# The combine stage of a routed feed-forward kernel: deeper rings for its inputs, and one load moved to another engine

## What was changed

The rings `got` and `xr1` grow from four slots to eight (`DEEP`) and share one semaphore per slot, which reaches 32 for each tile. SyncE issues four `x2t` loads and eight `xr1` loads, waits for all expert rows, issues eight `got` loads, and then for each tile s: waits for its finished sum, stores it, loads `xr1` and `got` of tile s+8. ScalarE issues the `x2t` load of tile i+4 right behind the copy of `rt` of tile i. `x2t`, `wts`, `acc` and `part` keep their sizes. VectorE and GpSimd compute the same; their slot numbers change, and GpSimd's wait for the residual merges into the wait ahead of L1382.

```diff
-            DEPTH = 4
+            DEPTH, DEEP = 4, 8
-            xr1 = esb("xr1", [P, DEPTH, DIM])
+            xr1 = esb("xr1", [P, DEEP, DIM])
-            got = esb("got", [P, DEPTH, TOPK, DIM])
+            got = esb("got", [P, DEEP, TOPK, DIM])
...
+                def load_residual(i, d):
+                    sp.dma_start(xr1[:, d, :], at(x1_d, i)).then_inc(ld_got[d], 16)
+
+                def load_outputs(i, d):
+                    sp.dma_start(got[:, d, :, :].rearrange("p k d -> p (k d)"), at(yt_t, i)).then_inc(ld_got[d], 16)
+
                 def combine(s, ph):
-                    i, b = s, ph % DEPTH
-                    if live(i, TILES):
-                        if past(i, DEPTH):
-                            sp.wait_ge(rt_psum, i - DEPTH + 1)
-                        sp.dma_start(x2t[:, b, :, :].rearrange("p c t -> p (c t)"), at(xn2t_d, i))\
-                            .then_inc(ld_x2t[b], 16)
...
+                    b, d = ph % 2, ph % DEEP
+                    if live(s, TILES):
+                        sp.wait_ge(sum_done, 3 * (s + 1))
+                        sp.dma_start(at(out_t, s), acc[:, b, 2, :]).then_inc(st_out[ph % DEPTH], 16)
+                    if live(s + DEEP, TILES):
+                        load_residual(s + DEEP, d)
+                        load_outputs(s + DEEP, d)
+                for i in range(DEPTH):
+                    sp.dma_start(x2t[:, i, :, :].rearrange("p c t -> p (c t)"), xn2t_d[i]).then_inc(ld_x2t[i], 16)
+                for i in range(DEEP):
+                    load_residual(i, i)
+                for k in range(RING):
+                    sp.wait_ge(st_y[k], 16 * N // RING)
+                for i in range(DEEP):
+                    load_outputs(i, i)
+                pipeline(sp, DEEP, TILES - DEEP, TILES, DEEP, combine)
...
+                def load_x2t(i, d):
+                    act.dma_start(x2t[:, d, :, :].rearrange("p c t -> p (c t)"), at(xn2t_d, i))\
+                        .then_inc(ld_x2t[d], 16)
...
                         nc.scalar.activation(rt[:, b, :, :].rearrange("p c t -> p (c t)"), rt_ps, ACT.Copy)\
                             .then_inc(rt_done, 1)
-                run_combine(act, combine)
+                        if live(s - 1 + DEPTH, TILES):
+                            load_x2t(s - 1 + DEPTH, (ph - 1) % DEPTH)
+                pipeline(act, 2 * DEPTH, TILES - 2 * DEPTH, TILES + 5, 2 * DEPTH, combine)
...
-                        pool.wait_ge(ld_got[d], landed(i, DEPTH, d))
+                        pool.wait_ge(ld_got[d], landed(i, DEEP, d, 32))
```

More of the change, by code:

```diff
@@ L1156, in build @@
             sy_ps = [bank7[:, 0:DIM], bank6[:, 0:DIM]]
-            ld_x2t, ld_x1, ld_got, st_out = (
-                [esem(f"{n}{k}") for k in range(DEPTH)] for n in ("ld_x2t", "ld_x1", "ld_got", "st_out"))
+            ld_x2t, st_out = ([esem(f"{n}{k}") for k in range(DEPTH)] for n in ("ld_x2t", "st_out"))
+            ld_got = [esem(f"ld_got{k}") for k in range(DEEP)]
             (rt_psum, rt_done, g_psum, u_psum, sg_done, sh_done2, srt_psum, srt_done, sy_psum, sum_done,
@@ L1376, in combine @@
                 def combine(s, ph):
-                    i, b, d = s - 4, ph % 2, ph % DEPTH
+                    i, b, w, d = s - 4, ph % 2, ph % DEPTH, (ph - 4) % DEEP
                     if live(i, TILES):
                         pool.wait_ge(wts_done, i + 1)
-                        pool.wait_ge(ld_got[d], landed(i, DEPTH, d))
+                        pool.wait_ge(ld_got[d], landed(i, DEEP, d, 32))
                         nc.gpsimd.tensor_tensor(scaled[:, b, :, :], got[:, d, 0:2, :],
-                                                wts[:, d, 0:2].unsqueeze(2).broadcast_to([P, 2, DIM]), ALU.mult)\
+                                                wts[:, w, 0:2].unsqueeze(2).broadcast_to([P, 2, DIM]), ALU.mult)\
                             .then_inc(scaled_done, 1)
@@ L1389, in combine @@
                             .then_inc(part_done, 1)
-                        pool.wait_ge(ld_x1[d], landed(i, DEPTH, d))
                         pool.wait_ge(part_done, 2 * i + 1)
@@ L1446, in combine @@
                             nc.vector.scalar_tensor_tensor(
-                                out=acc[:, b, k + 1, :], in0=got[:, d, 2 + k, :], scalar=wts[:, d, 2 + k:3 + k],
+                                out=acc[:, b, k + 1, :], in0=got[:, d, 2 + k, :], scalar=wts[:, w, 2 + k:3 + k],
                                 in1=acc[:, b, k, :], op0=ALU.mult, op1=ALU.add).then_inc(sum_done, 1)
```

## The computation

```
x1  = x + cross_attention(layernorm(x), ctx)          # 16 heads of 16
x2  = layernorm(x1)
w_k, e_k = the 4 largest of softmax(x2 @ gate.T), of 32 experts, scaled to sum 1
out = x1 + shared(x2) + sum over k of w_k * expert[e_k](x2)
shared(x2) = ((silu(x2 @ Rg.T @ Ug.T @ Cg.T) * (x2 @ Ru.T @ Uu.T @ Cu.T)) @ Rd.T) @ Ud.T @ Cd.T
```

## Baseline

| | us |
|---|---|
| median of 3 runs | 849.14 (848.76 to 853.83) |
| the profiled execution's own time | 854.02 |
| its span, first to last instruction | 852.3 |
| TensorE's mean granted clock, share of full | 0.972 |
| TensorE's last expert product (L1244) starts | 719.11 |
| first combine product (L1315) starts | 719.64 |
| first `got` load issued | 724.81 |
| last sum of the last tile ends (L1446) | 849.4 |

### One profiled run, no edit

One profiled execution on the slowest core, in us unless ns is written; L12 is line 12 of the kernel. 1 busy time (PEld: TensorE's weight loads), 2 busy tenths in 40 slices (PEclk: granted clock), 3 DMA queues, 4 the chain that ended last, 5 costly groups with the idle time before them and its releaser, 6 DMA issues.

```text
span 852.3 us, 22206 instructions
## 1 busy us (share of the span) xinstructions
PE 773.8 (91%) x6030; PEld 641.5 (75%) x6031; DVE 586.4 (69%) x2018; ACT 470.2 (55%) x1410; POOL 490.2 (58%) x700
## 2 busy tenths in 40 slices
PE   3899999999999999729999999999999998998995
PEld 2566666666666666508899899989989998888884
DVE  2578888888888888554566566656656665586767
ACT  2678888888888888514444444444444443332231
POOL 0126566666666666576555555555555556565666
PEclk9999999999999999768999999999999999999998
DMA  6345655555555555659444444444443442677785
GB/s 194 102 126 175 218 177 177 173 172 172 178 179 181 185 182 175 199 171 300 124 130 129 131 123 130 129 122 130 129 130 119 129 142 75 229 236 226 238 252 177
DMA packets 101890, 142.02 MB, mean 167 GB/s; under 512 B 16171, under 2 KB 83043, under 8 KB 101219
## 3 DMA queue, kind: packets, MB, share of 16 engines
q1 hardware_dynamic: 87267, 100.66, 40.1%
q0 software_dynamic: 14592, 40.99, 13.6%
HBM read 86.73 MB, written 58.82 MB: 171 GB/s over the span
## 4 chain that ended last, share of the span: by engine, by line
PE 76%; DMA 8%; DVE 6%; issue 4%; POOL 3%; SPq 2%; ACT 1%; POOLq 0%; DVEq 0%; ACTq 0%
PE bank L1244 9%; PE bank L1252 8%; PE bank L472 6%; PE bank L1266 6%; PE bank L1268 6%; PE bank L1277 4%; PE bank L1259 4%; PE bank L529 4%; PE bank L419 4%; PE bank L436 4%; PE bank L505 4%; PE bank L547 3%; PE bank L458 3%; DMA got<-yt_d 3%; DVE acc L1446 2%
## 5 line engine op out<-in xcount | busy, mean ns | idle before, releaser
L1371 POOL DMA_INDIRECT yt_d<-yo,name_i x160 | 157.7, 986 | 29.5 <-issue 19.9
L771 POOL DMA_INDIRECT xs_d<-rgu,sloti x128 | 128.8, 1006 | 39.7 <-issue 32.5
L1416 DVE TENSOR_TENSOR h<-bank,gated 128x176 f32<-128x176 f32 x160 | 54.6, 341 | 87.6 <-ACT gated L1330 87.1
L1244 PE MATMUL bank<-down_w,rdt 128*128 x320 | 97.6, 387 | 18.4 <-issue 17.2
L1252 PEld LDWEIGHTS bank<-ht,rd_w 88*128 88x128 f32 x640 | 96.5, 191 | 8.4 <-issue 0.4
L1326 ACT ACTIVATE rdt<-bank 128x128 f32<-128x128 f32 x160 | 44.3, 277 | 103.2 <-PE bank L1252 103.0
L1330 ACT ACTIVATE gated<-bank 128x176 f32<-128x176 f32 x160 | 50.7, 317 | 86.9 <-PE bank L1268 86.3
L1252 PE MATMUL bank<-ht,rd_w 88*128 88x128 f32 x640 | 97.6, 274 | 0.0
L1369 POOL TENSOR_TENSOR fence<-ones 128x1 f32<-128x1 f32 x160 | 29.5, 184 | 111.7 <-DVE name_i L1406 111.3
L1405 DVE COPY yo<-bank 128x256 f32<-128x256 f32 x160 | 67.2, 420 | 24.6 <-PE bank L1244 24.5
L1411 DVE COPY ht<-bank 88x256 f32<-88x256 f32 x160 | 67.3, 421 | 20.8 <-PE bank L1259 11.4
(11 more groups left out here) (163 smaller groups left out, 1934.7 us busy)
## 6 DMA issues: line engine op xcount, KB each, us to landing
xg<-xs_d SPq DMA_DIRECT2D x160, 128.5 KB, 2.1
got<-yt_d SPq DMA_DIRECT2D x32, 512.0 KB, 4.6
raw<-in_raw SPq DMA_DIRECT2D x32, 496.0 KB
v<-v SPq DMA_DIRECT2D x128, 34.0 KB, 1.9
xs_d<-in_spare SPq DMA_DIRECT2D x4, 1028.0 KB, 6.1
xin<-in_x SPq DMA_DIRECT2D x32, 128.0 KB, 3.5
ctxt<-in_ctxt SPq DMA_DIRECT2D x32, 128.0 KB, 3.9
xres<-in_x SPq DMA_DIRECT2D x32, 128.0 KB
```

The costliest lines, as they stand in the source:

```text
L771: nc.gpsimd.indirect_dma_start(xs_d, bass.IndirectOffsetOnAxis(sloti[:, b, k:k + 1], 0), rgu[:, b, k, :], None)\
L1244: nc.tensor.matmul(y_ps[b], rdt[:, b, :], weight(down_w, DOWN), start=True, stop=True)\
L1371: nc.gpsimd.indirect_dma_start(yt_d, bass.IndirectOffsetOnAxis(name_i[:, b, :], 0), yo[:, b, :], None)\
```

## A guess before measuring

No engine is full: late got loads and x2t waits cost TensorE 0.48 us per tile. Gains of 10.0 (period) and 1.75 (end), less 1.0 (start), make 10.75 us: 849.14 becomes 838.4, range 834 to 847.

## Timing with the edit

The kernel now needs 1.4% less time.

The changed kernel takes 837.33 us (median of 4 runs, 836.83 to 839.34) against 848.95 for the kernel before (4 runs). The ratio is 0.9857, with a 95% interval from 0.9833 to 0.9881: faster by 1.4%. The prediction said 838.4.

A forecast was written before the change was run, and what follows sets the result against it.

The forecast's parts named there:

- Bound and direction: Combine phase: late got delays GpSimd, then VectorE, then TensorE, whose own x2t waits add; 0.48 us lost per tile.
- Steady period: Combine phase, tiles 6 to 31: time per tile falls from 3.82 to 3.42 us, a gain of 10.0 us.
- carried the difference over to the median: Whole kernel: sum made on the profiled execution of 854.02 us, its gain subtracted from the median of 849.14.
- What the lead is worth: Combine loads: GpSimd's got requested eight tiles ahead, so the period nears TensorE's 3.34 us.
- Start: First combine tiles: first store queued behind eight got loads delays the sums of tile 2 to 741.0; loss about 1.0 us.
- End: From the last tile's L1295 to the end of the span: 10.5 us becomes 8.75, a gain of 1.75 us.
- x2t on ScalarE: Combine phase: the x2t load's issue fits ScalarE's 0.72 us pause between two copies; counted as nothing.
- Engines in each other's way: Combine phase: GpSimd's work lengthens VectorE's sums, period 3.6 us, 842.8 us in all; chance 0.26.
- full exclusion: Combine phase: VectorE and GpSimd exclude each other wholly, 3.7 us per tile, 845.4 us; chance 0.05.
- Stores drowned in loads: Combine phase: stores land behind queued loads, DMA sets a period of 4.17 us, 860.0 us in all; chance 0.05.
- waits beyond tile 4: Combine phase: VectorE waiting for stores past that tile would show DMA as the limit and the forecast wrong.
- Loads not earlier: Combine phase: each load still waits for a sum, so GpSimd still waits and time stays at 849; chance 0.06.

The follow-up runs named there:

- The order alone: Changed kernel with rings of four and x2t back on SyncE, so only SyncE's order differs from the kernel before: 836.42 us, ratio 0.9854.
- one slot idle: Changed kernel with rings of four and each load issued one tile later, tile s+3 behind the sum of tile s: 845.36 us, ratio 0.996.
- the four `acc` slots: Changed kernel with four acc slots instead of two, VectorE waiting for the store of the tile four before: 835.33 us, ratio 0.9867.
- where VectorE was the bound: Changed kernel with half of x2t in L1316 and two thirds of sh in L1296 not multiplied: 832.21 us, one run.

## Looking back

### Why the prediction was right, and where it was not

**Bound and direction.** The reading of the waits held: GpSimd's wait for `got` fed VectorE's wait for `part`, which fed TensorE's wait for `sh`, and with it gone TensorE's pass is the period.

**Steady period.** Forecast 3.42, measured 3.32. I had added 0.08 for a late VectorE, which never came: TensorE waits for `sh` in no tile from 6 to 30. By the profiled pair the term is 95.54 - 82.93 = 12.6 us, not 10.0. But the 3.82 was itself too high: the second profile of before has 3.70. From that execution to this one the term is 92.60 - 82.93 = 9.7. Both periods were put too high by about the same, 0.12 and 0.10, and that left their difference, and the sum, right: this is luck. The step that failed is the one that carried the difference over to the median: by the profiled executions the gain is 854.02 - 836.83 = 17.2 us, by the medians 11.6, and the sum was 10.75. The last L1296 started at 827.03, not near 832.5. From the second profile of before the combine phase goes from 128.2 to 835.1 - 718.30 = 116.8 us: 11.4, near the medians.

**What the lead is worth.** "GpSimd's `got` is now requested eight tiles ahead" was true and not the cause. The prediction had the cause in its first part (SyncE stood at the store until 733.64, the fourth `got` left at 734.99) and did not turn it into a question of one slot. The order alone gives 3.32; one slot idle gives 3.56. What pays is a lead of four tiles, and the prediction had asked for eight.

**Start.** Forecast: the sums of tile 2 16.2 us behind the first `got` issue (741.0 against 724.81), measured 737.79 - 723.48 = 14.3 (14.7 in the second profile, where VectorE stands 2.5 us for the store). Forecast loss 1.0; the start went from 26.62 to 25.80 by the first profile of before, and from 25.07 by the second; with 25.43, the second profile of the changed kernel, it lies between a gain of 1.2 and a loss of 0.7. The mechanism was right, as the four `acc` slots show. The rate was mis-sized: the burst ran at 412. The 293 GB/s was a mean over 7 us whose last one moved only 152, when the three loads that SyncE had issued were all but done; and 381 was not the best microsecond, as the earlier trace rows suggests, but 417 was. At 417 the forecast's 4.59 MB take 11.0 us and the sums of tile 2 come 12.6 us behind the first `got` issue. The measured 14.3 lies between that and the forecast: by 737.5 some 5.1 MB had been moved (the sum of the microseconds from 724 on), more than the forecast had put ahead of the store. The granted clock stayed at 2.4 GHz through it.

**End.** Forecast gain 1.75, measured 10.5 - 8.07 = 2.4. VectorE had begun its last three tiles 0.14 us before the last L1296 started (826.89 against 827.03), and the last of them, with GpSimd done, took the pair of sums in 1.00 us, as in the earlier trace rows, where the prediction had put 1.46:

```profile
831.32 1.00 DVE L1452 SCALAR_TENSOR_TENSOR acc<-got,wts,acc 128x256 f32<-128x256 f32 x2
```

**x2t on ScalarE.** Costed at nothing, and so it is; in the new order its place shows no clear difference (837.71 against 837.33; 836.42 against 834.75 and 836.70). That is what the Trainium skill (DMA: Bandwidth & Descriptors, Issuing engines are not separate DMA queues) says of a second issuer: it saves only the time of the issue. In the old order the move was worth 0.4%, because it took one transfer out from between the store that SyncE waited for and the next `got`; that is the explanation I hold, and the experiment alone does not separate it from a shorter queue.

**Engines in each other's way.** It came as described: GpSimd waits for VectorE's last sum in 28 tiles, and L1446 went from 0.73 (0.78 in the second profile of before) to 0.85 us on average. But I had let the weights' copy, 0.51 us (0.71 in that second profile), stay as long as it was or longer, and it fell to 0.20:

```profile
L1452 DVE SCALAR_TENSOR_TENSOR acc<-got,wts,acc 128x256 f32<-128x256 f32 x64 | 54.2, 846 | 2.3
L1457 DVE TENSOR_SCALAR wts<-weights 128x4 f32 (+1 forms) x32 | 6.3, 196 | 0.0
```

It now comes where GpSimd stands idle for VectorE's last sum: the copy at 822.40, GpSimd's next operation at 822.57. So VectorE's need is 3.07, 3.13 with the late stores, not 3.6, and hides under TensorE's 3.34. It is also more than the 2.79 us between three stores that the prediction took as the nearest row; that pace did not last in any run. A full exclusion is refuted again: its sum was 3.7 us.

**Stores drowned in loads.** Refuted. Stores land in 3.4 us (median; 2.6 before) and VectorE waits for them at tiles 2 and 3 only. In the second profile of the changed kernel it waits at tile 5 too, 0.87 us of 4.2 in all, and the period is 3.32 all the same; waits beyond tile 4 were the sign that I had named for this rival, and it was too sharp. The queues were at 73% from 746 to 830, but the loads are over by 812: while they run, the share is 0.87 at 280 GB/s, inside the 85 to 95% that I had named.

**Loads not earlier.** Refuted by GpSimd's waits.

### What to carry to other kernels

In a stream that issues loads and stores in order, count after which event each load can really be issued, not how many slots its ring has: a load placed behind the wait for the next result loses one slot. Before a ring is doubled, try to move the load right behind the event that frees its slot; here that gave the whole gain with the old memory. When a gain is carried from one profiled execution to a median, profile the kernel twice: here the two profiles of the same kernel differed by 4.4 us in the very phase that was changed.

### What the runs showed of the hardware that I had not expected

Eight queued loads of 512 KB, in rows of 4 KB, with three `x2t` loads among them, moved 407 to 430 GB/s in every microsecond from 726 to 736, with the busy share at 1.0. Mixed traffic was not slow in itself: from 736 to 740, when two stores, two `xr1` and two `got` loads stood in the queue, 373 to 415 GB/s were moved. Yet the steady traffic of the same mix gave 280 at a share of 0.87, and before 293 at 0.88. So 308 to 333 GB/s, a rate divided by its busy share, was no ceiling. Why a share of 0.87 goes with less than 0.87 of the burst's rate is not shown.

VectorE's multiply-adds with two operands in memory took 0.50 us alone, 0.73 and 0.78 on average in the two profiles before, 0.85 after and 0.92 where VectorE was the bound, the last four beside the same GpSimd work. The weights' copy went the other way: 0.51 and 0.71 before, 0.20 and 0.20. The price of the meeting went from one instruction to another as the two engines shifted against each other.
